# Cross attentions: the last key's probability and the reciprocal sums turned by VectorE and spread by two constant products per tile; one quadrant of the value copies moved from ScalarE to GpSimd

**Trace summary.** The page is one execution under the profiler, slowest core; times in us unless marked ns, Lnnn a source line. Parts: engine busy times, 40 slices in busy tenths (PEclk is TensorE's granted clock), DMA queues, the critical chain, the costliest instruction groups (busy, mean ns, idle before and its releaser), DMA issues. The chain is left out here.

```text
span 1078.1 us, 40095 instructions
## 1 busy us (share of the span) xinstructions
PE 913.6 (85%) x14508; PEld 779.0 (72%) x14509; DVE 771.4 (72%) x1764; ACT 648.8 (60%) x2043; POOL 631.4 (59%) x708
## 2 busy tenths in 40 slices
PE   4899999989679999977799899998998975469982
PEld 3787787878568898863598588877887743459872
DVE  7787878777767777739265788888778877656544
ACT  6898898888544344333343788888888733124332
POOL 6888888888222222207574488888888600047772
PEclk9999999999899999968799999999999977569996
DMA  7110110110210000020012511110110000111124
GB/s 232 42 42 21 39 39 20 39 34 8 103 75 2 0 0 0 1 59 21 25 51 72 218 43 25 36 39 20 39 39 20 4 1 1 40 25 49 49 50 140
DMA packets 24808, 47.53 MB, mean 44 GB/s; under 512 B 5088, under 2 KB 16736, under 8 KB 24096
## 3 DMA queue, kind: packets, MB, share of 16 engines
q1 hardware_dynamic: 20768, 38.43, 11.9%
q0 software_dynamic: 3968, 8.13, 2.9%
HBM read 39.34 MB, written 7.21 MB: 43 GB/s over the span
## 5 line engine op out<-in xcount | busy, mean ns | idle before, releaser
L457 ACT ACTIVATE x_probs<-x_sc,x_nmax 128x257 f32<-128x257 f32 x512 | 236.4, 474 | 64.3 <-DVE x_nmax L550 61.5
L642 PE MATMUL x_sc<-x_kt,x_qbd 128*128 128x257 f32 x1024 | 251.9, 389 | 4.1 <-ACT x_probs L457 2.9
L558 DVE STREAM_TRANSPOSE x_probsT<-x_probs 128x512 f32<-128x512 f32 x256 | 179.7, 702 | 78.5 <-ACT x_probs L457 75.6
L642 PEld LDWEIGHTS x_sc<-x_kt,x_qbd 128*128 128x128 f32 x1024 | 180.3, 191 | 38.5 <-ACT x_probs L457 12.9
L550 DVE TENSOR_REDUCE x_nmax<-x_sc 128x2 f32<-128x514 f32 x256 | 165.1, 675 | 22.1 <-PE x_sc L642 21.3
L298 POOL TENSOR_TENSOR x_qbd<-x_qt,consts 128x512 f32<-128x512 f32 x128 | 134.7, 1053 | 43.4 <-DVE x_qt L503 20.3
L1321 POOL DMA_INDIRECT f_rows<-inbox,source x62 | 63.3, 1020 | 113.1 <-POOLq L1047 90.1
L408 ACT COPY cross_vb<-x_vs 32x512 f32<-32x512 f32 x192 | 117.3, 611 | 3.1
L628 PE MATMUL x_pj<-cross_ctx_hl,cross_whi 128*128 128x258 f32 x256 | 81.9, 340 | 35.4 <-POOL cross_ctx_hl L184 29.3
L661 PE MATMUL x_oacc<-x_probsT,cross_vb 128*32 128x32 f32 x8192 | 98.0, 199 | 11.0 <-DVE x_probsT L558 10.3
L457 ACT ACTIVATION_READ_ACCUMULATOR x_probs<-x_sc,x_nmax 128x1 f32 x512 | 103.7, 203 | 0.0
(11 more groups left out here) (250 smaller groups left out, 1815.0 us busy)
## 6 DMA issues: line engine op xcount, KB each, us to landing
cross_ctx_raw<-in_ctx SPq DMA_DIRECT2D x64, 258.0 KB, 3.8
w<-in_f_w SPq DMA_DIRECT2D x1, 3456.0 KB, 12.9
w<-in_f_w SPq DMA_DIRECT2D x1, 3072.0 KB, 10.2
inbox<-rows SPq DMA_DIRECT2D x2, 1024.0 KB, 5.6
rows<-f_outbox SPq DMA_DIRECT2D x8, 256.0 KB, 4.5
w<-in_f_w SPq DMA_DIRECT2D x1, 1728.0 KB, 16.4
w<-in_f_w SPq DMA_DIRECT2D x1, 1536.0 KB, 13.4
x<-in_x SPq DMA_DIRECT2D x2, 512.0 KB, 4.7
```

The source lines that it names most:

```text
L457: nc.scalar.activation(probs[q][:, j, :], sc[j // 2][:, j % 2, 0:KV], ACT.Exp, bias=nmax[q][:, j:j + 1], accum_out=sums[q][:, j:j + 1]).th ...
L558: nc.vector.transpose(probsT[q][:, 2 * h:2 * h + 2, :], probs[q][:, 2 * h:2 * h + 2, 0:256]).then_inc(s["p_transposed"], 1)
L642: last = nc.tensor.matmul(sc[j // 2][:, j % 2, 0:KV], qbd[p][:, b, G * j:G * (j + 1), :], KT[p][:, b, 0:KV], start=True, stop=True)
```

**Timings so far.**

- time, median of 3 runs: 1077.92 us (1075.14 to 1080.0)
- profiled execution: 1079.96 us, span 1078.1 us
- first cross attention, 100 to 150 us: busy PE, DVE, ACT, POOL: 47.02, 40.59, 43.51, 42.00 us
- second cross attention, 700 to 750 us: the same: 45.58, 40.26, 41.36, 42.11 us
- from one tile to the next, first attention: 16.0 us (100 exponentials, of 16 per tile, in 100 us)
- from one tile to the next, second attention: 16.42 us (exponentials that start at 739.96 and 756.38 us)
- one exponential (ACT L457): 474 ns, four per step
- value copy, one quadrant: ACT L408, POOL L290: 611 ns, 1042 ns
- GpSimd per tile: four query products L298, split L178, L184: 1053, 1905, 2393 ns each
- probability transpose 128x512 (DVE L558), two per step: 702 ns

**Task.**

```python
def _L1_xattn_ref(x, z, Wq, Wkv, Wo):          # x: 64x32x128, z: 64x257x64
    Q = (x @ Wq.T).reshape(B, xN, 16, 8)
    KV = (z @ Wkv.T).reshape(B, zN, 2, 16, 8)
    K, V = KV[:, :, 0], KV[:, :, 1]
    attn = jnp.einsum('bqhd,bkhd->bhqk', Q, K) * 8 ** -0.5
    attn = jax.nn.softmax(attn, axis=-1)
    O = jnp.einsum('bhqk,bkhd->bqhd', attn, V).reshape(B, xN, 128)
    return O @ Wo.T
x = x + _L1_xattn_ref(_layernorm(x, axis=-1), ctx_512, ...)
```

**Change tried.**

`probs` gets eight columns per j instead of the single 257th: column 256 is the last probability, column 257 takes the reciprocal sum, the others are zero. VectorE turns these 32 columns in one instruction per step (`turn_ends`), into `ends` of the tile. Once per tile TensorE multiplies two constant matrices with `ends` (`spread_ends`), in place of GpSimd's two mask products per step and the two products of TensorE that use them. Quadrant 2 of the value copies goes from ScalarE to GpSimd, and GpSimd's order within a tile is written anew.

```diff
-ACT_QUADS, POOL_QUADS = (0, 1, 2), (3,)
+ACT_QUADS, POOL_QUADS = (0, 1), (2, 3)
+END = 8
-        probs = [sb(f"probs{n}", [P, J, KV]) for n in range(2)]
+        probs = [sb(f"probs{n}", [P, J, KV - 1 + END]) for n in range(2)]
+        ends = [sb(f"ends{n}", [P, BT, S]) for n in range(2)]
...
             def tile(t, p, first, last):            # GpSimd
-                for b in range(BT):
...
-                    wait(pool, s["rl_done"], n - 1)
...
-                    pool.wait_ge(s["exp_done"], 4 * n + 4)
-                    nc.gpsimd.tensor_tensor(spread[q][:, 0], rowmask, probs[q][:, :, KV - 1:KV], ALU.mult)
...
-                    nc.gpsimd.tensor_tensor(spread[q][:, 1], rowmask, rsum[q], ALU.mult)
-                    # then b 0: values(t, half 1), queries 0, 1; b 1: split high; b 2: split low,
-                    # values(t + 1, half 0); b 3: queries 2, 3
+                pool.wait_ge(s["qbd_ready"], 4 * t + 4)
+                pool.wait_ge(s["exp_done"], 16 * t + 4)
+                spread_values(t, p, 1)
+                pool.wait_ge(s["v_pool"], NP * (2 * t + 2))
+                if not last:
+                    queries(t + 1, 1 - p, 0)
+                    pool.wait_ge(s["qbd_ready"], 4 * t + 5)
+                    queries(t + 1, 1 - p, 1)
+                    pool.wait_ge(s["qbd_ready"], 4 * t + 6)
+                if splits:
+                    pool.wait_ge(s["exp_done"], 16 * t + 8)
+                    split_high(nc, pool, s, B, t + 2, p)
+                    split_low(nc, pool, s, B, t + 2, p)
+                    pool.wait_ge(s["ctx_split"], 2 * t + 6)
+                if not last:
+                    spread_values(t + 1, 1 - p, 0)
+                    pool.wait_ge(s["v_pool"], NP * (2 * t + 3))
+                    pool.wait_ge(s["exp_done"], 16 * t + 16)
+                    queries(t + 1, 1 - p, 2)
+                    pool.wait_ge(s["qbd_ready"], 4 * t + 7)
+                    queries(t + 1, 1 - p, 3)
...
-                    wait(act, s["spread_ready"], 2 * (n - 1))
+                    wait(act, s["ends_turned"], n - 1)
...
-                    quadrants = ACT_QUADS[2:] if b % 2 else ACT_QUADS[:2]
+                    quadrants = ACT_QUADS[1:] if b % 2 else ACT_QUADS[:1]
...
             def second_half(n, q):                  # VectorE
                 turn(n, q, 1)
-                wait(dve, s["spread_ready"], 2 * (n - 1))
-                nc.vector.reciprocal(rsum[q][:, :], sums[q][:, :]).then_inc(s["rsum_ready"], 1)
+                nc.vector.reciprocal(probs[q][:, :, KV], sums[q][:, :]).then_inc(s["rsum_ready"], 1)
+
+            def turn_ends(n, q, p, b):
+                dve.wait_ge(s["rsum_ready"], n + 1)
+                nc.vector.transpose(ends[p][:, b, :], probs[q][:, :, KV - 1:]).then_inc(s["ends_turned"], 1)
...
                     maximum(n, b % 2, 0)
                     maximum(n, b % 2, 1)
+                    if b:
+                        turn_ends(n - 1, 1 - b % 2, p, b - 1)
+                    elif not first:
+                        turn_ends(n - 1, 1, 1 - p, 3)
                     turn(n, b % 2, 0)
...
-            def spread_rows(t, p, b):               # TensorE, every step
-                pe.wait_ge(s["spread_ready"], 2 * n + 2)
-                nc.tensor.matmul(oacc_last[p][:, cols], spread[q][:, 0], con["eye4"], start=True, stop=True)
-                nc.tensor.matmul(oacc_rsum[p][:, cols], spread[q][:, 1], con["eye4"], start=True,
-                                 stop=True).then_inc(s["rl_done"], 1)
+            def spread_ends(t, p):                  # TensorE, once per tile
+                pe.wait_ge(s["ends_turned"], 4 * t + 4)
+                turned = ends[p][:, :, :].rearrange("p b q -> p (b q)")
+                nc.tensor.matmul(oacc_last[p], con["choose"][:, 0:P], turned, start=True, stop=True)
+                nc.tensor.matmul(oacc_rsum[p], con["choose"][:, P:2 * P], turned, start=True,
+                                 stop=True).then_inc(s["ends_spread"], 1)
...
-                    if b >= 2:
-                        spread_rows(t, p, b - 2)
-                    elif not first:
-                        spread_rows(t - 1, 1 - p, b + 2)
+                    if b == 1 and not first:
+                        spread_ends(t - 1, 1 - p)
```

More of the change, by code:

```diff
@@ L160, in cross_semaphores @@
     names = ("ctx_loaded", "w_split", "ctx_split", "q_mm", "q_ready", "qbd_ready", "pair_scored",
-             "max_ready", "exp_done", "p_transposed", "rsum_ready", "spread_ready", "pv_done", "rl_done", "concat_step",
+             "max_ready", "exp_done", "p_transposed", "rsum_ready", "ends_zeroed", "ends_turned", "pv_done", "ends_spread", "concat_step",
              "concat_ready", "out_mm", "x_updated", "k_mm", "k_ready", "v_mm", "v_copied", "v256_ready",
@@ L230, in cross_attention @@
     NA = len(ACT_QUADS)
+    NP = len(POOL_QUADS)
     KB = 256 // 32
@@ L254, in cross_attention @@
         sums = [sb(f"sums{n}", [P, J]) for n in range(2)]
-        rsum = [sb(f"rsum{n}", [P, J]) for n in range(2)]
-        spread = [sb(f"spread{n}", [P, 2, J, G, DH]) for n in range(2)]
         cc = sb("cc", [P, 3, P])
@@ L286, in spread_values @@
                 wait(pool, s["pv_done"], 4 * (t - 1))
-                for g in quadrants:
+                pool.wait_ge(s["v_turned"], 2 * t + h + 1)
+                for k, g in enumerate(quadrants):
                     r = slice(32 * g, 32 * g + 32)
-                    pool.wait_ge(s["v_turned"], 2 * t + h + 1)
+                    wait(pool, s["v_pool"], NP * (2 * t + h) + k)
                     nc.gpsimd.tensor_tensor(VB[p][r, 2 * h * KB:2 * (h + 1) * KB, :, g, :].rearrange("p k j d -> p (k j) d"),
@@ L301, in queries @@
                     con["qmask"].unsqueeze(2).broadcast_to([P, J * G, S]), ALU.mult).then_inc(s["qbd_ready"], 1)
+            for a in probs:
+                nc.gpsimd.memset(a[:, :, KV:], 0.0).then_inc(s["ends_zeroed"], 1)
             if opening:
@@ L321, in _ @@
                     spread_values(0, 0, 0)
-                    pool.wait_ge(s["v_pool"], 1)
+                    pool.wait_ge(s["v_pool"], NP)
                 queries(0, 0, b)
@@ L329, in tile @@
                 splits = not (isinstance(t, int) and t + 2 >= T)
-                for b in range(BT):
-                    n = 4 * t + b
-                    q = b % 2
-                    wait(pool, s["rl_done"], n - 1)
[L335 to L346, removed]
-                    pool.wait_ge(s["exp_done"], 4 * n + 4)
[L348 to L377, removed]
@@ L453, in tile @@
                     wait(act, s["p_transposed"], 2 * (n - 1))
-                    wait(act, s["spread_ready"], 2 * (n - 1))
+                    wait(act, s["ends_turned"], n - 1)
                     for j in range(J):
                         act.wait_ge(s["max_ready"], 2 * n + j // 2 + 1)
-                        nc.scalar.activation(probs[q][:, j, :], sc[j // 2][:, j % 2, 0:KV], ACT.Exp,
+                        nc.scalar.activation(probs[q][:, j, 0:KV], sc[j // 2][:, j % 2, 0:KV], ACT.Exp,
                                              bias=nmax[q][:, j:j + 1],
@@ L513, in values @@
                 wait(dve, s["v_act"], NA * (2 * (t - 1) + h + 1))
-                wait(dve, s["v_pool"], 2 * (t - 1) + h + 1)
+                wait(dve, s["v_pool"], NP * (2 * (t - 1) + h + 1))
                 nc.vector.transpose(VS[:, 2 * h * KB:2 * (h + 1) * KB, :].rearrange("p k d -> p (k d)"),
@@ L518, in finish @@
             def finish(t, p):
-                dve.wait_ge(s["rl_done"], 4 * t + 4)
+                dve.wait_ge(s["ends_spread"], t + 1)
                 dve.wait_ge(s["v256_ready"], t + 1)
@@ L562, in second_half @@
                 turn(n, q, 1)
-                wait(dve, s["spread_ready"], 2 * (n - 1))
-                nc.vector.reciprocal(rsum[q][:, :], sums[q][:, :]).then_inc(s["rsum_ready"], 1)
+                nc.vector.reciprocal(probs[q][:, :, KV], sums[q][:, :]).then_inc(s["rsum_ready"], 1)
+            def turn_ends(n, q, p, b):
+                dve.wait_ge(s["rsum_ready"], n + 1)
+                nc.vector.transpose(ends[p][:, b, :], probs[q][:, :, KV - 1:]).then_inc(s["ends_turned"], 1)
+            dve.wait_ge(s["ends_zeroed"], 2)
             def tile(t, p, first, last):
@@ L589, in _ @@
             second_half(4 * T - 1, 1)
+            turn_ends(4 * T - 1, 1, 1, 3)
             finish(T - 1, 1)
@@ L653, in weigh @@
                 pe.wait_ge(s["v_act"], NA * (2 * t + b // 2 + 1))
-                pe.wait_ge(s["v_pool"], 2 * t + b // 2 + 1)
+                pe.wait_ge(s["v_pool"], NP * (2 * t + b // 2 + 1))
                 if b == 0:
@@ L664, in weigh @@
                 last.then_inc(s["pv_done"], 1)
-            def spread_rows(t, p, b):
-                n = 4 * t + b
-                q = b % 2
-                cols = slice(S * b, S * (b + 1))
-                pe.wait_ge(s["spread_ready"], 2 * n + 2)
```

(17 more changed lines are left out.)

**Forecast.** The prediction took a loop through ScalarE and VectorE as the bound, passing GpSimd on the second attention's even steps. From 1078 us, gains of 16 x 1.05 + 16 x 1.4 = 39 us, some 4 given back: 1043 us, range 1030 to 1060.

**After the run.** The edit saved 2.9% of the run time.

The changed kernel takes 1046.53 us (median, 1043.79 to 1050.8) against 1077.84 us; the ratio is 0.971 (95% interval 0.967 to 0.975), 31 us less. The profiled executions differ by 34.6 us (spans 1078.1 and 1043.5 us), and the attentions account for nearly all of it. From the start of the first exponential to the start of the last, the first attention went from 255.2 us (27.8 to 283.0) to 239.1 (27.5 to 266.6), and the second from 254.3 us (608.1 to 862.4) to 236.9 (595.1 to 832.0). That is 16.1 + 17.4 = 33.5 us.

What follows compares the result with a forecast made beforehand.

Steps and rivals of the forecast that it cites:

- on even steps ScalarE's copy ends last in the loop: First attention, steps with even batch: ScalarE's copying outlasts VectorE's first half of the maximum; moving one copy saves 1.05 us per tile.
- the first attention's 17 us: First attention: the predicted gain from moving one value copy to GpSimd, 16 tiles x 1.05 us.
- GpSimd's wait for the second attention: Second attention, even steps: the coming context's product waits 1.04 us for GpSimd's split, then the maximum 0.99 us for TensorE.
- 1.4 us per tile: Second attention: predicted gain, 1.0 us from the earlier split and 0.4 us of copies, over 16 tiles.
- the sum of 39.2: Both attentions: predicted gains of 16 x 1.05 and 16 x 1.4 us, given as 39 us in the prediction.
- the 4 us held back for the ends and for friction: Whole kernel: the ends of each attention and friction were to give back some 4 us of the gain.
- the split: Second attention, GpSimd: split of the context runs right after the second batch's exponentials, several us earlier, for 1.0 us per tile.
- GpSimd fits narrowly: GpSimd, per tile: an estimated 12.7 us of work and some 1.8 us of gaps fit a tile of about 15 us.
- The strongest way to a slower kernel: GpSimd becomes the longest chain, half a us per tile longer than before, giving 1094 us; chance of slower 0.04.
- VectorE's new transpose costs nothing: VectorE, each step: the added 128x32 transpose stands where about half a us is idle, so nothing was counted.
- TensorE's fewer products: TensorE in the attentions: it sheds small products; the prediction gave this no size.

**Why the prediction was right, and which steps of it were off.**

The prediction said 1043 us (1030 to 1060), faster; measured were 1046.53 us, from 1077.84.

**The main cause: the change shortened two chains at once, and either alone was worth little.** Before, the first cross attention was held by a loop through ScalarE and VectorE of 16.0 us per tile (15.5 in the second), and both by GpSimd's own list of work of 16.4 us per tile. With GpSimd relieved of its mask products and the value copy (one quadrant of 32 partitions) put back on ScalarE the kernel took 1067.99 us (11.5 us less than before). With that copy left out altogether and GpSimd as it was, it took 1078.26 us against 1079.47 (no difference). With the copy moved to GpSimd and nothing else, it took 1145.4 us (one execution). Only with both chains shortened is a tile 14.9 us long throughout, and the time 1046.53 us.

**Right: on even steps ScalarE's copy ends last in the loop.** The prediction took 0.45 + 0.60 us per tile from the rows in which two copies of ScalarE (1.24 us) end after the first half of the maximum; the rows themselves give 0.48 + 0.63. Where the loop set the pace before and after, tiles of the first attention went from 16.0 to 14.9 us. With the copy put back on ScalarE, the exponential again starts 0.6 us after the maximum is there, at 121.81 us instead of some 121.2.

**Wrong: that this alone was the path of the first attention.** The prediction booked the first attention's 17 us to the copy and named GpSimd's wait for the second attention only. GpSimd was full in both. Its high split of the context, once per tile, came every 16.4 us while ScalarE's tiles took 16.0, so it was falling behind, and the 16.0 us lasted only until its delay reached the others: from about 184 us on, tiles took 16.4. With the copy left out of ScalarE altogether, tiles took 15.0 us three times and soon 16.4. For that kernel the prediction's reading of the loop gives a gain of at least 17 us, and there was none. For the change it came out since GpSimd is relieved too.

That the first attention's 16.1 us (from first to last exponential) stand so near to 17 is partly luck. By the starts of one instruction per tile, nine tiles of 16.0 us gained 9.2 us together, five of 16.4 us gained 7.1 us, and the first tile took 1.0 us longer.

**Mis-sized: the second attention.** 1.4 us per tile were taken from one stretch (739.96 to 756.38 us, 16.42 us) and multiplied by 16: 22.4 us. Measured: 17.4 us. The first five full tiles of that attention took 15.5 us (as from 666.70 to 682.20), and only from about 700 us on 16.4. The late ones gained 1.5 us each, close to what was predicted; the early ones gained 0.6, which makes 4 of the missing 5 us. These 5 us are nearly all of the 5.7 us by which the two attentions (33.5 us) fell short of the sum of 39.2; the 4 us held back for the ends and for friction covered most of it, by luck: they were worked out from no row.

**Right in effect, imprecise in reason: the split.** The prediction put its gain down to the split of the context being run several us earlier by a new order. It does come earlier. Counted from ScalarE's last-key copy of the same tile, the low split ended 6.6 us after it late in the attention before (223.20 and 216.63 us), and 1.1 us after it in the kernel after (146.39 and 145.28 us). But the order of GpSimd's work is the old one without the mask products, and with one wait for exponentials less. More than half of the 5.5 us is that GpSimd is no longer late (3.2 us, by which it fell behind from 70 to 217 us); the rest is a shorter list. TensorE's waits for the split, 5.2 us from 700 to 800 us before, are gone after.

**Right: GpSimd fits narrowly.** It waits up to 0.7 us per tile for exponentials; its busy share of the attention hardly moved (84.09 before, 84.65 after, of 100 us), but the tiles are shorter, 12.6 us of work in each of 14.9 us. The strongest way to a slower kernel, GpSimd as the longest chain, was real in kind: it is what happens if the mask products stay (18.7 us per tile, 1145.4 us).

**Right: VectorE's new transpose costs nothing.** It takes 0.20 us per step, 128 times, and stands in front of a wait for exponentials that still lasts 0.37 us. With the transpose made twice the kernel took 1047.21 us (1045.35 to 1048.22), inside the spread of the kernel with one; on the path it would have been over 20 us more.

**TensorE's fewer products gave nothing either, as far as the runs show.** With them gone but the copy still on ScalarE, tiles took the 16.0 and 15.5 us of the early tiles before; with them all in place but the copy left out, the first tiles took 15.0 us. No run changed their number by itself. Not tried either was GpSimd's list with the old throttle of one more wait.

From 283.0 to 608.1 us before and 266.6 to 595.1 after, between the attentions, the profiled executions differ by 3.4 us against the change, and after the second attention by 4.2 us in its favour; the change doesn't touch these parts, and runs of the same kernel differ by as much.

**What to carry to other kernels.**

An engine with a long program of its own can pace a kernel and not look it. GpSimd here was busy for 84% of the time, less than ScalarE with 88%, and was full: nearly all its idle time lay in gaps of under 0.3 us between its own instructions. Measure each engine's own period from one tile to the next at an early and at a late place; if the two differ between engines, one is falling behind, and the steady state is the slower one. And where work moves from one engine to another, make room there first: moving the same copy gained 21 us with the mask products gone from GpSimd, and lost 66 us with them in place.

**What the runs showed of the hardware.**

A GpSimd instruction of two inputs cost about the same on 32 partitions as on 128: 1042 ns for 32x512 (an addition) and 1053 ns for 128x512 (a product). The same 32x512 copy took ScalarE 611 ns. The Trainium skill, "GPSIMD Engine Reference", section "2. Architecture", says that each of GpSimd's eight cores owns 16 partitions for ordinary compute. It doesn't say that fewer partitions cost the same, but it fits: on 32 partitions two cores have as much to do as before and six have nothing. The trace agrees, by the two numbers above.

Between two GpSimd instructions of one tile 0.07 to 0.28 us were idle in the kernel before (118.7 to 135.8 us), and up to 0.34 us in the kernel after where only its own instruction ended the wait. With 16 instructions per tile it came to 2.6 us of a 16.4 us tile.

VectorE's transpose of 128x32 took 198 ns, and 170 ns for a second one right behind it, against 702 ns for 128x512: a sixteenth of the data took about a quarter of the time.
